# A transformer block's tail worked in two halves of the rows, with projections set between the steps of attention

**Profiler page.** One profiled execution on the slowest core, in us unless ns is written; L12 is line 12 of the kernel. 1 busy time (PEld: TensorE's weight loads), 2 busy tenths in 40 slices (PEclk: granted clock), 3 DMA queues, 4 the chain that ended last, 5 costly groups with the idle time before them and its releaser, 6 DMA issues.

```text
span 1930.6 us, 46185 instructions
## 1 busy us (share of the span) xinstructions
PE 1869.6 (97%) x20631; PEld 1373.6 (71%) x20642; DVE 1031.2 (53%) x2444; ACT 748.8 (39%) x1130; POOL 24.7 (1%) x34
## 2 busy tenths in 40 slices
PE   8999999999999999999999999999999978989988
PEld 6777777777777777777777777777777755568443
DVE  6354545454545454545454545454545445445876
ACT  4243434343434343434343434343434332455333
POOL 0000000000000000000000000000000003100000
PEclk9999999999999999999999999999999988995999
DMA  5010101010101010101010101010101033640000
GB/s 194 23 48 23 48 23 48 23 48 23 48 24 48 23 48 23 48 23 48 23 48 23 48 23 48 23 48 23 48 23 48 2 131 127 84 180 3 0 17 28
DMA packets 58133, 88.54 MB, mean 46 GB/s; under 512 B 19024, under 2 KB 35408, under 8 KB 56656
## 3 DMA queue, kind: packets, MB, share of 16 engines
q1 hardware_dynamic: 57936, 85.59, 14.4%
HBM read 81.39 MB, written 4.19 MB: 44 GB/s over the span
## 4 chain that ended last, share of the span: by engine, by line
PE 92%; DVE 4%; ACT 1%; issue 1%; DMA 0%; SPq 0%; ACTq 0%; DVEq 0%
PE PS L343 23%; PE PS L344 20%; PE PS L345 20%; PE PS L414 6%; PE PS L778 6%; PE PS L397 6%; PE PS L433 5%; PE PS L808 2%; PE PS L910 1%; PE PS L852 1%; PE PS L837 1%; PE PS L825 1%; ACT prob L519 0%; DMA c_raw<-in_ctx 0%; DVE raw L1044 0%
## 5 line engine op out<-in xcount | busy, mean ns | idle before, releaser
L343 PE MATMUL PS<-c_hi,wk_hi 128*128 128x512 f32 (+2 forms) x1024 | 374.5, 366 | 9.0 <-DVE c_lo L1387 9.0
L344 PE MATMUL PS<-c_lo,wk_hi 128*128 128x512 f32 (+2 forms) x1024 | 354.6, 346 | 0.3 <-issue 0.3
L345 PE MATMUL PS<-c_hi,wk_lo 128*128 128x512 f32 (+2 forms) x1024 | 351.4, 343 | 0.0
L343 PE MATMUL PS<-wv_hi,c_hi 128*128 128x512 f32 (+1 forms) x832 | 339.8, 408 | 0.6 <-DVE kT L479 0.6
L344 PE MATMUL PS<-wv_lo,c_hi 128*128 128x512 f32 (+1 forms) x832 | 330.1, 397 | 0.0
L345 PE MATMUL PS<-wv_hi,c_lo 128*128 128x512 f32 (+1 forms) x832 | 326.2, 392 | 0.0
L477 ACT ACTIVATE kT<-PS,bk_col 128x512 f32<-128x512 f32 (+2 forms) x176 | 111.4, 633 | 518.8 <-PE PS L345 518.8
L579 DVE CUSTOM_DVE_ANT_0 prob<-PS,nmask,nmax 128x402 f32<-128x402 f32 x384 | 221.2, 633 | 154.9 <-issue 154.9
L343 PEld LDWEIGHTS PS<-c_hi,wk_hi 128*128 128x128 f32 x1024 | 192.3, 188 | 113.2 <-issue 58.2
L519 ACT ACTIVATE prob<-prob,nmax 128x1608 f32<-128x1608 f32 x128 | 208.4, 1632 | 16.8 <-DVE nmax L579 16.8
L345 PEld LDWEIGHTS PS<-c_hi,wk_lo 128*128 128x128 f32 x1024 | 192.8, 188 | 23.2 <-issue 0.4
(11 more groups left out here) (165 smaller groups left out, 1784.0 us busy)
## 6 DMA issues: line engine op xcount, KB each, us to landing
c_raw<-in_ctx SPq DMA_DIRECT2D x31, 1024.0 KB, 5.3
c_raw<-in_ctx SPq DMA_DIRECT2D x16, 644.0 KB, 5.1
c_raw<-in_ctx SPq DMA_DIRECT2D x18, 512.0 KB, 4.2
raw<-in_w_gate SPq DMA_DIRECT2D x1, 4096.0 KB, 12.3
raw<-in_w_up SPq DMA_DIRECT2D x1, 4096.0 KB, 23.1
raw<-in_w_down SPq DMA_DIRECT2D x1, 4096.0 KB, 13.9
x_n<-in_x SPq DMA_DIRECT2D x1, 2048.0 KB, 15.6
x_res<-in_x SPq DMA_DIRECT2D x1, 2048.0 KB, 8.6
```

The lines of the kernel that those rows point to most:

```text
L343: pe.matmul(psum, lh, rh, start=(i == 0), stop=False)
L344: pe.matmul(psum, lh, rl, start=False, stop=False)
L345: last = pe.matmul(psum, ll, rh, start=False, stop=(i == n - 1))
```

**Timings so far.**

- measured, median of 3 (lowest to highest): 1933.41 us (1933.39 to 1935.26)
- profiled execution, its own time: 1932.42 us
- its span in the profile: 1930.6 us
- TensorE busy: 1869.6 us (97%)
- VectorE busy: 1031.2 us (53%)
- ScalarE busy: 748.8 us (39%)
- GpSimd busy: 24.7 us (1%)
- chain that ended last: PE 92%, DVE 4%, ACT 1%, issue 1%

**Reference program.**

```python
x = x + cross_attn(layernorm(x), ctx, ctx, mask, ...)   # 16 heads of 32, 64 queries x 1601 keys
x = x + self_attn(layernorm(x), ...)                    # reshape(b, 16, 64, 32): a head is 4 rows of 512
x = x + ffn(layernorm(x), w_gate, w_up, w_down)

def self_attn(x, ...):
    q, k, v = ((x @ w.T + b_).reshape(b, h, t, d) for w, b_ in ...)
    q, k = rope(q), rope(k)                             # one angle for all rows
    p = softmax(q @ k^T / sqrt(d));  o = p @ v
    return o.transpose(0, 2, 1, 3).reshape(b, t, m) @ wo.T + bo

weight_quant(w): scale = 1 / mean(|w|); clip(round(w * scale), -1, 1) / scale
act_quant(x):    scale = 127 / max(|row|); clip(round(x * scale), -128, 127) / scale
ffn(x) = bitlinear(silu(bitlinear(x, w_gate)) * bitlinear(x, w_up), w_down)   # inner width 2048
```

**Patch.** The row tiles are taken in the order 0, 2, 4, 6, 1, 3, 5, 7 and in two halves of four.

- In the last cross-attention phase, "y" of seven tiles is set between scores, transposes and weighing; only the tile of the last two sequences is left for after it. The statistics of the first four tiles are taken there too. Weights for it are loaded earlier.
- "q" and "k" are made of half the rows at a time (128 columns for each matmul instead of 256). Self-attention runs as two `attend` calls of 8 steps; halves of "q" of the second half's rows are set between the steps of the first, and halves of "z" of the first half's rows between the steps of the second. "k" of the second half stands between the two.
- Scores of self-attention have two PSUM banks instead of four, so that the projections have banks of their own.
- GpSimd scales and rounds the feed-forward weights instead of ScalarE; VectorE's two passes of ternary values stay two, and are spread over "v", the first `attend` and "z".
- Values go to the scratch tensor and back in pieces, one tile at a time; some buffers move.

The core of the diff:

```diff
+TILE_AT = [2 * (p % 4) + p // 4 for p in range(RT)]
...
+            if rows:
+                for n in range(SB):
+                    scores(n)
+                    rows(n)
+                turn(0)
+                rows(4, 0)
+                turn(1)
+                rows(4, 1)
+                turn(2)
+                rows(5, 0)
+                turn(3)
+                rows(5, 1)
+                weigh(0)
+                rows(6, 0)
+                weigh(1)
+                rows(6, 1)
+                return
...
+            if not fills:
+                lay("act", act, b, s, 0)
+                raise_exp(2)
+                lay("act", act, b, s, 1)
+                raise_exp(3)
+                lay("act", act, b, s, 2)
+                lay("act", act, b, s, 3)
+                return
...
+                if rows and n == SB - 1:
+                    rows(0)
                 cap(n)
             normalise(0)
             normalise(1)
-            if s == 0:
+            if rows:
+                rows(1)
+                lay("dve", dve, b, s, 0)
+                normalise(2)
+                lay("dve", dve, b, s, 1)
+                rows(2)
+                normalise(3)
+                lay("dve", dve, b, s, 2)
+                rows(3)
+                lay("dve", dve, b, s, 3)
+                rows(4)
+                rows(5)
+                moments()
+                take_outputs_of()
+            elif s == 0:
...
-        FILLS2 = [("y", t, "dve") for t in range(RT)] \
-            + [(kind, t, e) for group in GROUPS for kind, e in (("h", "act"), ("v", "dve")) for t in group] \
-            + [("q", t, "act") for t in range(NC // 2)] \
-            + [("k", t, "dve") for t in range(NC // 2)]
...
+        TAIL = [("y", p, "dve") for p in range(RT)]
+        for group in GROUPS:
+            TAIL += [("h", p, "act") for p in group] + [("v", p, "dve") for p in group]
+        TAIL += [("q", (0, n), "act") for n in range(4)] + [("k", (0, n), "dve") for n in range(4)]
+        SHARED = len(TAIL)
+        TAIL += [("q", (1, n), "act") for n in range(4)] + [("k", (1, n), "dve") for n in range(4)]
+        TAIL += [("o", p, "act") for p in GROUPS[0]] + [("z", p, "dve") for p in GROUPS[0]]
+        ALONE = len(TAIL)
+        TAIL += [("o", p, "act") for p in GROUPS[1]] + [("z", p, "dve") for p in GROUPS[1]]
+        TAIL += [("x", p, "act") for p in GROUPS[0]]
...
+        TAIL_BANKS = [4 + n % 4 if n < SHARED else 6 + n % 2 if n < ALONE else (n - ALONE) % 8
+                      for n in range(len(TAIL))]
...
+        def fill2(pe, kind, i, half=None):
+
+            n = at2[(kind, i)]
+            bank = PS[:, TAIL_BANKS[n], :]
+            if half != 1:
+                same = [m for m in range(n) if TAIL_BANKS[m] == TAIL_BANKS[n]]
+                if same:
+                    pe.wait_ge(*emptied2_by(same[-1]))
+                elif TAIL_BANKS[n] >= FB0:
+                    pe.wait_ge(*emptied_at(B - 1, max(o for o in range(NF[0]) if FB0 + ALL_BANKS[o] == TAIL_BANKS[n])))
+            part = range(KC) if half is None else range(2 * half, 2 * half + 2)
...
+            elif kind in ("q", "k"):
+                u, m = i
+                if i == (0, 0):
+                    pe.wait_ge(aw_loaded[kind], 16)
+                for cc in (range(4) if half is None else part):
+                    c = 4 * m + cc
+                    for k in range(KC):
+                        for j in range(4):
+                            mm = pe.matmul(bank[32 * j:32 * j + 32, cc * P:(cc + 1) * P],
+                                           aw[kind][:, k, DK * c:DK * c + DK],
+                                           featT[:, k, (2 * j + u) * P:(2 * j + u + 1) * P],
+                                           start=(k == 0), stop=(k == KC - 1))
...
+                if m:
+                    pe.wait_ge(shifted2, 2 * m)
+                if m in (0, STEPS // 4):
+                    pe.wait_ge(*emptied2_by(at2[("k", (4 * m // STEPS, 3))]))
+                    pe.wait_ge(*emptied2_by(at2[("q", (4 * m // STEPS, 3))]))
...
+            def attend(u, fills):
+
+                first, last = STEPS // 2 * u, STEPS // 2 * (u + 1) - 1
+                self_scores(first // 2)
+                fill2(pe, *fills[0], 0)
+                for st in range(first, last + 1):
+                    if st % 2 and st < last:
+                        self_scores(st // 2 + 1)
+                    self_turn(st)
+                    if st > first:
+                        self_weigh(st - 1)
+                    if st < last:
+                        h = st - first + 1
+                        fill2(pe, *fills[h // 2], h % 2)
+
+            fill2(pe, "y", RT - 1)
+            for group in GROUPS:
+                for kind in ("h", "v"):
+                    for p in group:
+                        fill2(pe, kind, p)
+            for kind in ("q", "k"):
+                for m in range(4):
+                    fill2(pe, kind, (0, m))
+            attend(0, [("q", (1, m)) for m in range(4)])
+            fill2(pe, "k", (1, 0))
+            self_weigh(STEPS // 2 - 1)
+            for m in range(1, 4):
+                fill2(pe, "k", (1, m))
+            for p in GROUPS[0]:
+                fill2(pe, "o", p)
+            attend(1, [("z", p) for p in GROUPS[0]])
             self_weigh(STEPS - 1)
...
+            for kind, i, _ in TAIL[ALONE:]:
...
-            def round_weights(i, q):
-
-                act.wait_ge(wmean_step, 2 * i + 2)
-                act.activation(quarter_of(raw, q), quarter_of(raw, q), ACT.Copy, scale=wscale[:, i:i + 1],
-                               bias=MAGIC).then_inc(w_scaled, 1)
...
+                act_empty(act, "h", p)
+            layernorm_sqrt(act, GROUPS[1], r2, ln2_step, ln2_sqrt)
             for q in range(4):
-                act.wait_ge(emptied2["act"], ring2.emptied(at2[("h", RT - 1)]))
+                sum_weights(0, q)
+            for p in GROUPS[1]:
+                act_empty(act, "h", p)
+            for m in range(4):
+                act_empty(act, "q", (0, m))
+            for q in range(4):
                 sum_weights(1, q)
...
+            attend(0)
+            act.wait_ge(v_stored[0], 16 * RT // 2)
+            act.wait_ge(v_stored[1], 16 * RT // 2)
+            for q in range(2):
+                sum_weights(2, q)
+            for p in GROUPS[0]:
+                act_empty(act, "o", p)
+            for q in range(2, 4):
+                sum_weights(2, q)
+            attend(1)
+            for p in GROUPS[1]:
+                act_empty(act, "o", p)
+            layernorm_sqrt(act, GROUPS[0], r2, ln3_step, ln3_sqrt)
...
+            for i in range(3):
+                if i == 1:
+                    for t in range(RT):
+                        pool.wait_ge(h_ready, t + 1)
+                        pool.tensor_tensor(x_res[:, t, :], x_res[:, t, :], bias_rep["o"][:, :],
+                                           ALU.add).then_inc(o_added, 1)
                 pool.wait_ge(wsum_ready, i + 1)
                 pool.partition_all_reduce(wtot[:, i:i + 1], wsum[:, i:i + 1], P,
                                           bass.bass_isa.ReduceOp.add).then_inc(wtot_ready, 1)
-
-            for i in range(3):
-                total(i)
+                pool.wait_ge(wmean_step, 2 * i + 2)
+                for q in range(4):
+                    part = raw[:, q * FF:(q + 1) * FF]
+                    pool.tensor_scalar(part, part, wscale[:, i:i + 1], MAGIC, ALU.mult, ALU.add).then_inc(w_scaled, 1)
...
-            def clamp_weights(i, q):
-
-                part = raw[:, q * FF:(q + 1) * FF]
-                dve.wait_ge(w_scaled, 4 * i + q + 1)
-                dve.tensor_scalar(part, part, MAGIC + 1.0, MAGIC - 1.0, ALU.min, ALU.max).then_inc(w_clamped, 1)
-
             def ternary(i, q):
                 part = slice(q * FF, (q + 1) * FF)
...
+                dve.wait_ge(w_scaled, 4 * i + q + 1)
+                dve.tensor_scalar(terns_of[i][:, part], raw[:, part], -MAGIC, 1.0, ALU.add, ALU.min).then_inc(w_taken, 1)
+                dve.wait_ge(w_taken, 4 * i + q + 1)
+                dve.tensor_scalar(terns_of[i][:, part], terns_of[i][:, part], -1.0, None,
+                                  ALU.max).then_inc(tern_ready, 1)
...
+            normalise2(GROUPS[0])
+            dve_empty(dve, "y", RT - 2)
+            dve_empty(dve, "y", RT - 1)
+            layernorm_moments(dve, GROUPS[1], added_rows("y"), x_res, st2, ln2_step)
+            normalise2(GROUPS[1])
...
+            for p in range(4):
+                dve_empty(dve, "v", p)
+            total_weights(0)
+            mean_weight(0)
+            for p in range(4, RT):
+                dve_empty(dve, "v", p)
+                ternary(0, p - 4)
+            for m in range(4):
+                dve_empty(dve, "k", (0, m))
+            total_weights(1)
+            mean_weight(1)
...
+                    if st - first >= 2:
+                        take_output2(st - 2)
```

(203 more changed lines are left out.)

487 lines of the change are left out of this document (158 added, 329 removed).

**Predicted.** The prediction took TensorE as poorly used in two tail stretches (idle time, low clock) and VectorE as bounding the feed-forward entry. 20 + 14 - 5 = 29 us faster, about 1905; it predicted 1907 us, range 1891 to 1930.

**Effect.** Change in run time: -0.36%.

The changed kernel takes 1926.95 us (median of 9 runs, 1923.83 to 1927.66) against 1933.39 us before (9 runs, 1930.04 to 1937.18): a ratio of 0.9964, 95% interval 0.9954 to 0.9975. It is faster, by a quarter of what was forecast. The profiled execution's span is 1923.6 us, against 1930.6.

The account below looks back on a forecast made before the run.

Parts of the forecast that it names:

- The first term: Last cross-attention phase: seven of eight "y" tiles move in, 24 us; the phase stretches 3 to 5 us, gaining about 20.
- the strongest way to the other side: Self-attention: projections do not hold the clock up, 50 us of work take 100, total about 1954 us; chance of slower 0.10.
- the second term: Self-attention with half of "q" and "z": about 50 us needed instead of 73; after 8 to 10 of stalls, 14 gained.
- The stalls: Ahead of each self-attention half: VectorE must wait for sums and means of the weights, 8 to 10 us lost.
- The third term: Entry to the feed-forward part: VectorE's ternary passes and the second half's norm stay ahead, some 5 us come back.

**Why the prediction was wrong: 26 us forecast, 7 us measured.**

**Main cause of the outcome.** The output projection inside the last cross-attention phase carries the gain: alone in the kernel before it gave 13.3 us (ratio 0.9931, 0.9916 to 0.9946), more than the whole change (0.9964, 0.9954 to 0.9975). The other part, self-attention in halves of the rows, was to gain 14 us and loses about 6. The main reason is that it makes queries and keys with matmuls of half the width and twice the number: TensorE is busy with them for 62.7 us instead of 55.8, and beside large transfers it runs out of instructions and stands still (8.0 us instead of 0.5). Such matmuls alone made the kernel before 13.6 us slower (ratio 1.0072, 1.0057 to 1.0087). The rounding on GpSimd costs 4 to 6 us more (the change with rounding on ScalarE: 0.9935, 0.9920 to 0.9950). Even without that the second part gains nothing: the ratio is then that of the output projection alone.

**The first term, 20 us for the output projection, was near.** From the end of the phase before to the first transposes of normed rows the stretch fell from 62.1 to 44.6 us, 17.5. Just ahead of it 2.5 were lost: the weighing (probabilities times values) before the last phase, now beside the earlier loads, stood still for 2.0 us, until 1.4 us after a packet of instructions had landed. The phase itself grew from 33.8 to 39.2 us, by 5.4, where 3 to 5 were forecast.

**The clock was foreseen rightly, and the strongest way to the other side did not happen.** The prediction said that projections between the steps would hold TensorE's clock up, and priced the case that they would not. They did: the granted clock was 0.91 and 0.95 of full speed over the two halves, against 0.50 before. That is 2.4 GHz for most of the time, where 1.2 GHz had been granted throughout. A step's four transposes took 0.59 instead of 1.05 us, its weighing 0.60 instead of 1.01, a pair's scores 1.09 instead of 1.92. The kernel with the output projection moved alone kept 0.50 in self-attention, so the rise comes with the second part, which sets projections between the steps.

**The step that failed is the second term, a gain of 14 us.** The prediction let TensorE's work fall by 23 us, from 73 to 50, and gave 8 to 10 back to waits. It moved half of "q" and half of "z" at their old price of 14 us each, and had no term for an engine that waits for its own instructions. From the first query to the end of "z" TensorE's busy time fell by only 11.6 us (136.9 to 125.3), and its idle time rose by 16.9 (7.6 to 24.6): the stretch took 149.8 us instead of 144.5, a loss of 5.3 where 14 were to be gained, so 19 are missing. Work that did not go away is about 11 of them, and idle time beyond the 8 to 10 about 8. No run kept the rounding on ScalarE and took away the loads at once, so what the second part is worth without either cost is not shown.

- *Half-width matmuls were taken at the old price.* Queries and keys cost 6.9 us more of busy time, and "z" between the steps 3.0 more (30.7 instead of 27.7). The steps of attention themselves took 32.1 us instead of 50.3, a little less of a gain than forecast. In the kernel before, the width alone raised the busy time of queries and keys by 3.8 us.
- *Gaps for want of instructions had no price.* Idle time that no engine and no semaphore ends rose from 0.5 to 8.0 us (5.5 in "q" and "k", 2.5 in a weighing step beside them); narrow matmuls alone brought 11 into the kernel before. The gaps need two things at once. In the kernel before the same transfers beside 256-column matmuls left a gap of 0.5 us; and in the change without its two 4 MB loads the gaps fell to 0.6 us and the kernel to a ratio of 0.9910. The trace shows what ends them: in both large gaps of the change a packet of 16,384 bytes of the kind "instruction", which the profile counts apart from the program's own transfers (171 such packets in the run, 163 before), lands at 1675.8 and 1732.0 us; TensorE goes on 1.4 us later, and pauses again after exactly 128 matmuls. At the gaps these packets came 6 to 8 us apart; 128 narrow matmuls last 3.7 us, and 128 wide ones 7.0. That the packets come late because they stand behind the transfers' own is the natural reading; no run shows where they wait.
- *The stalls came to what was allowed, in part for another reason.* Waits for other engines rose by 9.3 us (7.1 to 16.4), within the 8 to 10. But those were meant for sums and means of the weights, and the longest, 6.9 us, is GpSimd's, for which the sum held nothing; that the size fits is luck. After each all-reduce GpSimd did nothing for about 7 us before its first rounding pass, and VectorE's work list stood still behind the ternary pass in the first half of self-attention: 5.8 us of waiting and 5.4 us for two passes that take 1.9 us otherwise. With the sum made by a TensorE matmul the 7 us were gone; with the rounding on ScalarE both costs were. The Trainium skill, "GPSIMD Engine Reference", section 2.1 (Instruction dispatch), tells of about 6 us for the first call to a freshly loaded kernel, without an instruction in the profile; this trace has 6.7 to 7.3 us, on the way from the all-reduce to an ordinary pass. The Trainium skill, "Trainium Architecture — The Big Picture", section "What this means for kernel authors", calls the SBUF ports that VectorE and GpSimd share an exclusive lock; the pass of 1.22 us that took 3.01 beside GpSimd's rounding agrees with such a collision, though these times alone don't tell a lock from a split.
- *The start of the second half* was among the stalls counted: 8.7 us from the last keys to VectorE's first step, with the weights' load and without it, 4.8 of them a wait of TensorE. The chain of waits leads there through ScalarE's list, two sums of the third matrix behind the "o" copies.

That the scores had two PSUM banks instead of four did no harm that the trace shows: TensorE's scores waited for 1.1 us in all, and that for keys.

**The third term, 5 us back at the entry to the feed-forward part, was near:** from the end of "z" to the end the kernel took 120.0 us instead of 117.3, 2.7 us, with VectorE busy for 25.7 of 27.8 us there.

**How it could have been seen.** The trace before showed the query and key matmuls beside the busiest transfers of the tail, 512 records for 28.0 us, and already one gap of 0.5 us there that nothing ended. The diff doubles their number, and the sum held no term for it. It held none for GpSimd either, whose one all-reduce per matrix had been followed by nothing that anything waited for.

**What to carry to other kernels.**

Split a change with several parts before believing its sum: one part gave 13 us here, the other took 6 back. When a split halves the width of matmuls, price twice the instructions, not only columns: set the time that 128 of them last (3.7 us here) against the distance of the instruction packets in stretches with large transfers (6 to 8 us here). Move elementwise work to GpSimd only where nothing waits for it soon after an all-reduce, and where VectorE is not busy with the same kind of pass.

**What the runs showed that was not expected.**

- TensorE stood still for up to 4.4 us at a time with nothing to wait for, when 128-column fp32 matmuls on 32-column tiles (about 29 ns a record) ran beside large transfers; the same tiles with 256 columns (about 55 ns a record) lost 0.5 us. Each of the large gaps ended 1.3 to 1.8 us after a 16,384-byte packet of the kind "instruction" had landed.
- GpSimd needs about 7 us between an all-reduce and the next ordinary pass: 7.1, 7.3 and 6.7 us of idle time in the change, and 7.2 us ahead of its additions with the rounding on ScalarE.
- A VectorE pass over 2,048 fp32 columns took 1.22 us alone and up to 3.01 beside a GpSimd pass; its bf16 pass took 0.69 alone and 2.35 beside one.
